# Transformer block on one core: work of the prologue is put in another order

### Which function is being tuned?

```python
mods = (jax.nn.silu(c) @ ada_w + ada_b)[:, None, :]
m0, m1, m2, m3, m4, m5 = jnp.split(mods, 6, axis=-1)
y = _modulate(_layer_norm(x), m0, m1)              # norm * (1 + m1) + m0
x = x + m2 * _attention(y, qkv_w, qkv_b, out_w, out_b)
y = _modulate(_layer_norm(x), m3, m4)
y = jax.nn.gelu(y @ w1 + b1, approximate=True)
x = x + m5 * (y @ w2 + b2)
```

### What does the change do?

Four things in the prologue are put elsewhere. On DVE the four norms of batch 1 move from ahead of the value pieces to behind the split of the first maxima, and on POOL their inverse deviations move ahead of a memset of `ks[1]`. Score tiles come three behind each value piece instead of four, and the last four follow the last value piece. The loads of the query and key weights wait until the first input has landed. On DVE the second half of the first modulation is taken up in two pieces, one ahead of the norms of batch 0 and one in their middle.

```diff
-SCORES_WITH_V = (0, 4, 8, 12, 16)
+SCORES_WITH_V = (0, 3, 6, 9, 12)
...
+        sp.wait_ge(xn_in, 64)
         for i in range(2):
             load_rows(sp, raw[i], wqk[:, i * D:(i + 1) * D], s_rawk[i])
...
         pool.wait_ge(s_v_lo, 2)
+        inverse_deviation(2, var_done, rstd_done)
+        pool.wait_ge(rstd_done, 4)
         pool.wait_ge(s_const, 6)
         pool.memset(f32(ks[1][96:3 * HD + 2, :, :]), 1.0).then_inc(s_const, 1)
-        pool.wait_ge(s_const, 7)
-        inverse_deviation(2, var_done, rstd_done)
         low_rows(1)
...
         mod_half(0, 1)
+        mod_half(1, 0)
         for t in range(NT):
+            if t == 2:
+                mod_half(1, 1)
             normalise(0, xt, rstd_done, xhat_done, t)
-        mod_half(1, 0)
-        mod_half(1, 1)
         weights_low(0)
...
-        for t in range(NT):
-            normalise(1, xt, rstd_done, xhat_done, t)
         for i, (half, t) in enumerate(V_FIRST):
             v_low(0, ("V", 0, half, t), pro)
             for n in range(SCORES_WITH_V[i - 1] if i else 0, SCORES_WITH_V[i]):
                 max_of(n, 0, n)
+        for n in range(SCORES_WITH_V[-1], N_SCORE):
+            max_of(n, 0, n)
         split_maxima(1, 0)
+        for t in range(NT):
+            normalise(1, xt, rstd_done, xhat_done, t)
         chunk_low(0, 0, 5, pro)
...
                 scores(n, 0, n)
+        for n in range(SCORES_WITH_V[-1], N_SCORE):
+            scores(n, 0, n)
         project(0, 0, 5, pro)
```

### What did one profiled run look like?

The page is one execution under the profiler, slowest core; times in us unless marked ns, Lnnn a source line. Parts: engine busy times, 40 slices in busy tenths (PEclk is TensorE's granted clock), DMA queues, the critical chain, the costliest instruction groups (busy, mean ns, idle before and its releaser), DMA issues.

```text
span 2183.9 us, 29587 instructions
## 1 busy us (share of the span) xinstructions
PE 2083.2 (95%) x11688; PEld 1728.8 (79%) x11688; DVE 1121.9 (51%) x1951; ACT 1031.1 (47%) x1330; POOL 466.5 (21%) x445
## 2 busy tenths in 40 slices
PE   7799999999999999999986999999999999999998
PEld 4656787787877878778763898989988898889887
DVE  5666777777777777777796233221131312222212
ACT  4365766767667676676676223231221323132311
POOL 3232332333323333233244110101000010101010
PEclk9999999999999999999997999999999999999999
DMA  8453334333343333423541501001020202020100
GB/s 272 124 147 116 105 122 147 101 115 108 120 147 102 114 107 121 150 76 114 196 111 39 174 1 69 8 22 55 1 77 1 77 1 77 1 77 1 53 3 22
DMA packets 106442, 189.55 MB, mean 87 GB/s; under 512 B 23000, under 2 KB 23000, under 8 KB 105792
## 3 DMA queue, kind: packets, MB, share of 16 engines
q1 hardware_dynamic: 102064, 173.77, 25.2%
q0 software_dynamic: 2080, 6.79, 1.1%
q10 hardware_dynamic: 2160, 7.10, 1.0%
HBM read 130.39 MB, written 56.70 MB: 86 GB/s over the span
## 4 chain that ended last, share of the span: by engine, by line
PE 77%; DVE 8%; issue 5%; ACT 3%; DMA 3%; POOL 3%; SPq 1%; ACTq 0%; POOLq 0%
PE mm L1478 29%; PE pv L1796 9%; PE pv L1644 6%; PE sct L1799 6%; PE scs L1799 6%; PE mm L1508 4%; PE mm L1540 4%; PE scs L1550 4%; PE sct L1694 3%; DMA ks<-qk_scr 2%; DVE rowneg L1162 2%; DVE e_lo L1316 1%; PE mm L469 1%; PE pv L1654 1%; SPq L508 1%
## 5 line engine op out<-in xcount | busy, mean ns | idle before, releaser
L1162 DVE TENSOR_REDUCE rowneg<-scs 128x1 f32<-128x512 f32 x512 | 347.1, 684 | 229.4 <-PE scs L1550 229.2
L1402 DVE TENSOR_TENSOR h_lo<-g_f,h_hi 128x512 fp32r<-128x512 f32 x144 | 105.0, 729 | 687.4 <-ACT h_hi L1103 687.4
L1100 ACT ACTIVATE g_f<-mm,b_sb 128x512 f32<-128x512 f32 x144 | 99.0, 688 | 668.8 <-PE mm L1478 668.8
L1036 ACT ACTIVATE e_f<-sct 128x1024 f32<-128x1024 f32 x256 | 260.5, 1018 | 127.2 <-PE sct L1694 124.4
L824 POOL TENSOR_TENSOR e_lo<-e_f,e_hi 128x512 fp32r<-128x512 f32 x128 | 168.2, 1314 | 692.2 <-ACT e_hi L1044 692.1
L1478 PE MATMUL mm<-z_hi,w_hi 128*128 128x512 f32 x720 | 285.2, 396 | 2.5 <-DVE z_lo L1309 2.0
L1478 PE MATMUL mm<-z_lo,w_hi 128*128 128x512 f32 x720 | 284.2, 395 | 0.0
L1796 PE MATMUL pv<-w_piece,h_hi 128*128 128x256 f32 x1024 | 278.0, 281 | 0.3 <-DVE h_lo L1402 0.3
L1044 ACT ACTIVATE e_hi<-e_f 128x1024 fp32r<-128x1024 f32 x256 | 271.0, 1058 | 7.2
L1316 DVE TENSOR_TENSOR e_lo<-e_f,e_hi 128x1024 fp32r<-128x1024 f32 (+1 forms) x256 | 258.7, 1010 | 8.3 <-ACT e_hi L1044 8.3
L1550 PE MATMUL scs<-ks,qs 108*128 108x512 f32 x512 | 222.2, 437 | 24.4 <-DVE rowneg L1162 19.0
(11 more groups left out here) (192 smaller groups left out, 4277.3 us busy)
## 6 DMA issues: line engine op xcount, KB each, us to landing
qk_scr<-dense SPq DMA_DIRECT2D x72, 512.0 KB, 3.1
qs<-qk_scr SPq DMA_DIRECT2D x192, 144.0 KB
ks<-qk_scr SPq DMA_DIRECT2D x192, 144.0 KB
xt<-in_x SPq DMA_DIRECT2D x32, 288.0 KB, 4.0
xn<-x SPq DMA_DIRECT2D x32, 288.0 KB, 6.7
xr<-x SPq DMA_DIRECT2D x32, 288.0 KB, 5.8
out_x<-xr SPq DMA_DIRECT2D x32, 288.0 KB, 2.1
res<-in_x SPq DMA_DIRECT2D x28, 288.0 KB, 6.7
```

Of the source, the lines that this page charges most:

```text
L1036: act.activation(e_f[:, unit % 2, :].rearrange("p (k t) -> p k t", k=2), sct[:, :, :], ACT.Exp, scale=SCALE).then_inc(sct_free, 1)
L1162: dve.tensor_reduce(rowneg[:, t, q * HQ + i:q * HQ + i + 1], scs[:, tile % 2, :], AX_X, ALU.max, negate=True).then_inc(scs_free, 1)
L1402: dve.tensor_tensor(h_lo[:, j % 2, :], g_f[:, j % 2, :], f32(h_hi[:, j % 2, :]), ALU.subtract).then_inc(s["h_done"], 1)
```

### How long did it take before?

| | us |
|---|---|
| median of the runs | 2178.98 |
| the profiled execution | 2185.64 |
| its span in the trace | 2183.9 |
| TensorE busy (share of the span) | 2083.2 (95%) |
| VectorE (DVE) busy | 1121.9 (51%) |
| ScalarE (ACT) busy | 1031.1 (47%) |
| GpSimd (POOL) busy | 466.5 (21%) |
| TensorE busy in the stretch 39 to 52 us / 52 to 60 us | 11.57 of 13 / 1.13 of 8 |
| TensorE busy in the stretch 60 to 81 us / 81 to 95 us | 16.56 of 21 / 12.57 of 14 |

### What was expected?

Behind the prologue TensorE was taken as busy nearly all the time, so prologue gains should reach the end. 7.2 + 1.8 + 0.5 = 9.5 us gave a forecast of 2169.5 us, between 2164.5 and 2174.0.

### What happened to the run time?

The edit hardly moved the run time (-0.44%).

The kernel after took 2169.91 us (median of seven runs, 2163.78 to 2173.28), the kernel before in seven runs 2180.49 us (2176.16 to 2182.5). The medians lie 10.6 us apart; the ratio with its 95% interval is 0.9956 (0.9943 to 0.9968): 9.6 us faster, between 7.0 and 12.4. The profiled execution took 2169.91 us, its span is 2168.1 us.

What follows compares the result with a forecast made beforehand.

Steps and rivals of the forecast that it cites:

- The norms gone from there are worth 7.2 us: Prologue, DVE: without batch 1's norms ahead, DVE is through the second value piece at about 53.2 instead of 60.4 us.
- The third value piece waits for a PSUM bank that DVE frees only behind the norms: Prologue, TensorE: claimed cause of the stall the change acts on; the four norms of batch 1 take 7.95 us.
- POOL is the reason: Prologue: POOL's subtraction for the output weights, running beside batch 1's norms, makes them take 7.95 us against batch 0's 2.05.
- The low rate of TensorE, 1.8 us, goes too: Prologue, third value piece: twelve products at 2.88 us, later 1.58; that loss, with the score tiles 1.8 us, disappears.
- The earlier modulation and the wait of the key weights together give 0.5 us: Prologue: batch 0's turning starts perhaps 0.8 us sooner, key weights land at about 21 instead of 19.89; 0.5 us for both.
- Threes against fours give nothing: Prologue score tiles: each round of threes is 0.6 us shorter, but four reductions are left at the end; no gain.
- The norms fit under the next projection: Prologue, behind the split: batch 1's norms, 2.05 us, fit under a projection of about 3.3 us.
- The way to the other side: Prologue: POOL's 5.07 us subtraction slows DVE's value pieces and maxima, key weights land 4 us late: 2183 us; slower given 0.02.

### Why was the prediction right in its total and wrong in a term?

The main cause of the measured gain is the move of the norms of batch 1. In their old place they ran beside POOL's two subtractions for the output weights (5.07 and 1.49 us); the first norm took 5.3 us and the second 1.65 us, each until 0.3 to 0.4 us behind the end of the subtraction beside it, and all four 7.95 us (the other two 0.57 and 0.65 us each; 2.05 us all four where POOL does not run beside them). DVE came to the first two value pieces and the first maximum only behind them, and TensorE stood still for 7.9 us. With the norms alone moved, the prologue ended 8.5 us sooner and the kernel took 2172.45 us against 2180.59; with the norms left in place and only POOL's subtractions put behind them, they took 2.05 us, the prologue ended 4.9 us sooner and the kernel took 2175.61 us. The whole change ended the prologue 6.2 us sooner.

- "The norms gone from there are worth 7.2 us" held: DVE was through the second value piece at 52.92 instead of 60.39 us, 7.5 us sooner.
- "The third value piece waits for a PSUM bank that DVE frees only behind the norms" names the right engine and the wrong bank. TensorE stood one step earlier, at the third score tile, which needs the bank of the first one; DVE reduces that one only behind the norms and two value pieces. The size of the wait was read rightly. The timeline of the kernel before:

```profile
61.04 1.40 PE L1550 MATMUL scs<-ks,qs 108*128 108x512 f32 x2 [7.91 <-DVE rowneg L1162]
```

- "POOL is the reason" held, as the kernel with POOL's subtractions behind the norms shows. On this the Trainium skill, SBUF — State Buffer, "Who interferes with whom", says that VectorE in its two-port modes, which `tensor_scalar` can enter, and GpSimd take a shared pair of ports for a whole instruction each, and that the one that comes second is blocked entirely. The trace agrees: POOL's first subtraction started at 51.65 us and the norm at 51.71, and the norm took 5.3 us instead of 0.57.
- "The low rate of TensorE, 1.8 us, goes too" is the step that failed. In the kernel before, the third value piece took 2.88 us for twelve products instead of 1.58, at a granted clock of 0.61 from 60 to 68 us. This went with the norms alone (8.5 = 6.7 up to the second piece + 1.8 behind it). In the profiled execution of the whole change it came back in other places: the third value piece took 2.29 us, two score tiles 1.48 us instead of 0.50 each, and the projection behind them 4.20 us instead of 3.2. Together with the late keys this took 18.2 us from the second piece to the split of the first maxima, where 16.2 were counted (18.0 before, less 1.8), and 8.65 us from there to the end of the prologue, where it had been 7.67. So of the 7.5 us won up to the second piece 1.3 were lost behind it, where 1.8 more were to be won. In a second execution the projection took 5.31 us and the prologue gave 6.1 us.
- "The earlier modulation and the wait of the key weights together give 0.5 us" is not shown. DVE was through the second value piece at 52.92 and 53.91 us in two executions of the whole change, at 53.73 with the norms alone moved and at 53.08 with all but the wait; two executions of the kernel before differ by as much (60.39 and 61.06). One step of it missed: the weights landed at 22.0 us, not at 21. In that execution ScalarE waited 3.70 us for a copy of the first projections to land (2.01 before), and the first keys held the first score tile until 52.92 us, which left DVE idle for 0.54 us. Without the wait that tile ran at 51.97 us and the prologue ended at 77.15 us, mostly because the low rate did not come. That the wait made the keys late is not shown either: in the second execution of the kernel before, which has no such wait, the tile was held for its keys until 54.05 us.
- "Threes against fours give nothing" held, in one execution of each: 16.4 and 16.1 us from the second value piece to the split of the first maxima, at the full rate.
- "The norms fit under the next projection" held: they ended at 73.5 us, the projection at 74.6.
- The way to the other side, that POOL would now slow the value pieces and maxima, did not happen: three maxima took 1.97 us beside POOL's subtraction and 1.96 behind it, and the key weights came 2.1 us late, not 4.

So the prologue gave 6.2 us where 9.5 were forecast. That the forecast time, 2169.5 us against 2169.91 measured, was met so closely is in part luck; the kernel before, too, took 2180.49 us in seven runs, 1.5 us more than in the three from which the forecast started. Behind the prologue the two executions of the kernel before took 2097.9 and 2088.4 us, those of the kernel after 2088.3 and 2093.7 us (span less start of the body): one kernel varies there by as much as the whole gain. The interval of the measured gain begins at 7.0 us. Whether the 0.8 us and more beyond 6.2 are a property of the new order or of the executions that were timed is open; nothing in the two pairs of traces shows the former.

### What carries over to other kernels?

When the same instructions take four times as long in one place as in another, look at what runs on the neighbouring engine at that moment, and test it by delaying the neighbour: two rows of the timeline, 7.95 against 2.05 us, were worth more here than any count of busy time. Move the victim behind work that does not need it, or delay the intruder; either removed the hold here, and the first gave more (2172.45 against 2175.61 us), as the new place had slack. A change in four parts should be measured in parts where a part can be told apart in the trace: here one part gave 8.5 us of the prologue in the execution profiled, and the whole gave 6.2 and 6.1, which the times of the kernels could not tell apart.

### What did the runs show of the hardware?

Not every VectorE instruction is held by GpSimd. Beside POOL's subtractions of 5.06 to 5.21 us, `bn_stats` of an SBUF tile took its usual 0.41 to 0.45 us and maxima from PSUM their usual 0.68 to 0.69 us each, while a `tensor_scalar` from SBUF to SBUF that takes 0.57 us alone took 5.3 us. POOL's long subtraction itself lost nothing, with 5.06 and 5.07 us beside the norms and 5.08 to 5.13 without them; the short one behind it took 1.49 and 1.50 us beside a norm and 1.40 or 1.41 without. The Trainium skill, SBUF — State Buffer, "Who interferes with whom", says that a VectorE instruction with at most one SBUF input outside the two-port modes does not contend; the rows of `bn_stats` and of the maxima agree.

TensorE's clock fell in the prologue in some executions and not in others with nearly the same waits. The windows view of the kernel after, of the kernel with the norms alone moved and of the second execution of the kernel after (columns: stretch, its length, busy time of PE, PEld, DVE, ACT and POOL with counts, granted clock, DMA share, GB/s):

```profile
52.00:60.00 8.00, 5.78 (x25) 4.55 (x26) 4.47 (x8) 0.83 (x2) 7.92 (x6) 0.79 0.68 218
60.00:68.00 8.00, 5.56 (x32) 4.17 (x30) 4.72 (x9) 0.83 (x2) 1.45 (x3) 1.00 0.91 245
68.00:73.00 5.00, 4.71 (x12) 3.20 (x12) 4.74 (x11) 0.00 (x0) 0.00 (x0) 0.66 0.68 211
```

```profile
60.00:68.00 8.00, 5.66 (x35) 4.43 (x33) 4.78 (x10) 0.82 (x2) 2.58 (x5) 1.00 0.94 251
68.00:73.00 5.00, 4.65 (x20) 3.27 (x20) 4.14 (x9) 0.64 (x2) 0.00 (x0) 1.00 0.80 194
```

```profile
60.00:68.00 8.00, 5.38 (x29) 3.87 (x27) 5.00 (x9) 0.83 (x2) 2.77 (x5) 0.98 0.94 257
68.00:73.00 5.00, 4.82 (x11) 3.22 (x12) 4.36 (x10) 0.00 (x0) 0.00 (x0) 0.50 0.78 202
```

TensorE was busy 5.56, 5.66 and 5.38 of the 8 us from 60 to 68 us, waiting for a maximum 1.1 to 1.2 us at a time, and in the five microseconds behind them the granted clock was 0.66, 1.00 and 0.50: the lower of its two levels, 1.2 GHz, for part or all of the stretch in two of the three. What decides between them the runs do not show. All three executions with the wait of the key weights met such a fall between 52 and 73 us, and neither of the two with the norms moved and no such wait did, but that is too few to call the wait its cause, and the kernel with the norms in place and POOL's subtractions behind them met one too without it (0.88 from 52 to 60 us).
